# Local attention written out over 32 tiles, with a new order on every engine and the squares on GpSimd

**Profile.** How to read it: one execution, slowest core, us unless ns; L and a number is a source line. 1 busy time by engine, 2 the same in 40 slices (tenths; PEclk the granted TensorE clock), 3 DMA queues, 4 the chain that set the end, 5 groups by cost and what they waited for, 6 DMA issues and landing times. The chain is left out here.

```text
span 2403.8 us, 43534 instructions
## 1 busy us (share of the span) xinstructions
PE 2169.8 (90%) x16033; PEld 1786.3 (74%) x16033; DVE 1778.7 (74%) x3023; ACT 1659.3 (69%) x4087; POOL 1016.5 (42%) x702
## 2 busy tenths in 40 slices
PE   5799999999999999999999758988887988888877
PEld 2599999999999999999999716766663566666634
DVE  3777777777787777777777568778775587777855
ACT  2477777777777777777777527888883378888832
POOL 3344444444444444444444334344441044444410
PEclk9799999999999999999999879899997998999978
DMA  5000001000011000110001121011110011011100
GB/s 171 19 17 14 15 19 27 17 15 14 14 25 25 13 19 15 25 22 16 14 14 26 21 92 28 22 26 25 23 26 5 1 27 26 22 26 23 25 5 35
DMA packets 97270, 60.81 MB, mean 25 GB/s; under 512 B 71426, under 2 KB 80044, under 8 KB 96564
## 3 DMA queue, kind: packets, MB, share of 16 engines
q1 hardware_dynamic: 97140, 59.08, 10.3%
HBM read 34.16 MB, written 6.55 MB: 17 GB/s over the span
## 5 line engine op out<-in xcount | busy, mean ns | idle before, releaser
L788 DVE TENSOR_TENSOR plA<-turned,phA 128x512 fp32r<-128x512 f32 (+3 forms) x512 | 285.1, 583 | 244.1 <-ACT phA L698 242.8
L684 ACT ACTIVATE p32A<-scA,nm 128x896 f32<-128x896 f32 (+3 forms) x257 | 245.7, 956 | 223.4 <-DVE nm L775 222.6
L846 POOL TENSOR_TENSOR qh<-qf,zero 128x512 fp32r<-128x512 f32 x130 | 135.3, 1041 | 610.5 <-DVE qf L748 610.5
L1337 POOL TENSOR_TENSOR pb_l<-pb_l,rs_l 128x512 f32<-128x512 f32 x128 | 157.5, 1230 | 377.0 <-DVE rs_l L1285 377.0
L698 ACT ACTIVATE phA<-turned 128x512 fp32r<-128x512 f32 (+3 forms) x512 | 251.3, 517 | 70.5 <-PE turned L538 70.5
L775 DVE TENSOR_REDUCE nm<-scA 128x1 f32<-128x896 f32 (+3 forms) x257 | 261.1, 1016 | 9.2 <-PE scA L526 9.2
L538 PE MATMUL turned<-ident,p32A 128*128 128x128 f32 x1664 | 243.9, 275 | 0.0
L1167 ACT ACTIVATE pb_l<-s_ps_l,nm_l,r_l 128x128 f32<-128x128 f32 x512 | 226.9, 459 | 0.0
L550 PE MATMUL po<-phA,vhl 128*128 128x256 f32 (+1 forms) x902 | 220.8, 283 | 0.0
L551 PE MATMUL po<-plA,vhl 128*128 128x256 f32 (+1 forms) x902 | 213.6, 282 | 0.0
L538 PEld LDWEIGHTS turned<-ident,p32A 128*128 128x128 f32 x1664 | 181.4, 141 | 16.9 <-issue 16.9
(11 more groups left out here) (216 smaller groups left out, 6370.7 us busy)
## 6 DMA issues: line engine op xcount, KB each, us to landing
vs_l<-v_l SPq DMA_DIRECT2D x140, 128.0 KB, 2.3
rb<-denominators SPq DMA_DIRECT2D x64, 256.0 KB, 4.1
split_weights<-whl SPq DMA_DIRECT2D x2, 2048.0 KB, 7.0
wts<-split_weights SPq DMA_DIRECT2D x10, 384.0 KB, 4.1
X<-in_xT_dram SPq DMA_DIRECT2D x1, 2048.0 KB
tab_of<-in_rot_dram SPq DMA_DIRECT2D x2, 1024.0 KB
out_dram<-X SPq DMA_DIRECT2D x4, 512.0 KB
w<-in_qkv_dram SPq DMA_DIRECT2D x1, 1536.0 KB, 7.3
```

Source lines behind the costliest of these rows:

```text
L684: act.activation(p32[s][u % 2][:, 0:w], sc[s][:, 0:w], ACT.Exp, bias=nm[:, s, u % 2:u % 2 + 1], accum_out=den[:, e, t:t + 1]).then_inc(exp ...
L788: dve.tensor_tensor(half_block(pl, t, j0, j1), src, half_block(ph, t, j0, j1).bitcast(F32), ALU.subtract).then_inc(pl_ready, 1)
```

**Starting point.**

| | before |
|---|---|
| median of 3 runs | 2406.57 us (2406.15 to 2411.63) |
| the profiled execution | 2405.91 us, span 2403.8 us |
| granted TensorE clock, mean over the span | 0.954 |
| busy over the span | PE 90%, DVE 74%, ACT 69%, POOL 42% |
| busy from 1700 to 1750 us (local attention, layer 0) | PE 43.5, DVE 39.7, ACT 43.7, POOL 24.1 of 50 us |
| from 1500 to 1750 us: PE waits at L1077 (`ta_ps`) for POOL's L1337 | 25.5 us in 19 waits |
| from 1500 to 1750 us: DVE waits at L1291 for PE's L1099 | 39.0 us in 23 waits |
| from 1500 to 1750 us: ACT waits at L1202 for PE's L1077 (`tb_ps`) | 33.5 us in 22 waits |

**Computes.**

```python
h = shift_token(x)                       # x: 4 x 1024 tokens of 128
q, k, v = jnp.split(h @ wqkv, 3, axis=-1)    # 8 heads of 64 each
q = l2norm(q) * qs
k = l2norm(k) * ksc
q, k = rotary_xpos(q, k)                 # q*cos*scale + rotate_half(q)*sin*scale, k with 1/scale
o = local_attention(q, k, v)             # window of 64 queries against its own and the previous 64 keys
x = x + o @ wo
...
sim = jnp.where(mask, -big, einsum('bhwid,bhwjd->bhwij', 8 * q, k)); attn = softmax(sim)
```

**Modification.** All loops of the local attention are written out over the tiles by Python (`ROUNDS`, 39 rounds; a call whose tile isn't real emits nothing), the hand-written prologues go, and each engine gets one order of calls for every round. The square of q and k moves from ScalarE (`ACT.Square`) to GpSimd (a product of `qk` with itself). Buffers stay as they were. The waits that protect a buffer are now written at the operation that overwrites it. Cut to its core, and without TensorE's waits:

```diff
-    NIT = NT // X
+    ROUNDS = range(-5, NT + 2)
...
         @block.sync
-            with sp.Fori(0, NIT) as it:
-                for x in range(X):
-                    sp.wait_ge(oT_ready, it * X + x + 2)
-                    shift_v(x + 3)
+            for t in range(NT):
+                x = t % X
+                sp.wait_ge(v_copied, t + 1)
+                if t >= 3:
+                    sp.wait_ge(o_ready, t - 2)
+                sp.dma_start(vs[64:P, x, :], v[0:64, x, :]).then_inc(v_shifted[x], 16)
+                if t < NT - 1:
+                    sp.dma_start(vs[0:64, (x + 1) % X, :], v[64:P, x, :]).then_inc(v_shifted[x], 16)
...
         @block.tensor
-                    project_qk((x + 1) % 2)
-                    project_v((x + 1) % 2)
-                    scores(0, nxt, mask)
-                    turn_probs(0)
-                    product()
-                    scores(1, nxt, mask)
-                    turn_probs(1)
-                    turn(0, x % 2)
-                    turn(1, x % 2)
-                    outputs(x)
+            for i in ROUNDS:
+                outputs(i - 1)
+                scores(0, i + 1)
+                turn_probs(0, i)
+                scores(1, i + 1)
+                product(i - 1)
+                turn_probs(1, i)
+                project_qk(i + 4)
+                project_v(i + 4)
+                turn(1, i + 2)
+                turn(0, i + 2)
...
         @block.scalar
-                    exps(0, t, x)
-                    norms(x + 2, t + 3)
-                    take_oT(t + 1)
-                    exps(1, t, x)
-                    copy_qk(t + 4, (x + 1) % 2)
-                    square(t + 4, (x + 1) % 2)
-                    take_v(t + 4, x + 3)
-                    take_pT(0, t)
-                    take_pT(1, t)
-                    take_qT(t + 3)
-                    take_kT(t + 3, x + 2)
+            for i in ROUNDS:
+                exps(0, i)
+                take_kT(i + 1)
+                take_qT(i + 1)
+                exps(1, i)
+                take_oT(i - 1)
+                copy_qk(i + 3)
+                norms(i + 2)
+                take_pT(0, i)
+                take_v(i + 3)
+                take_pT(1, i)
...
         @block.vector
-                    rotate(t + 3, x % 2)
-                    reciprocal(0, t)
-                    normalise_k(x + 2, t + 3)
-                    maxima(0, t + 1, (x + 1) % X)
-                    reciprocal(1, t)
-                    add_to_z(zoff(it, x - 1), t)
-                    split_tile(zoff(it, x + 4), x % 2, t + 5)
-                    maxima(1, t + 1, (x + 1) % X)
-                    squares(t + 4)
-                    turn_cos(tile_in_batch(it, x + 3), t + 4, (x + 1) % 2)
+            for i in ROUNDS:
+                turn_cos(i + 2)
+                reciprocal(0, i)
+                split_tile(i + 5)
+                squares(i + 2)
+                reciprocal(1, i)
+                rotate(i + 2)
+                maxima(0, i + 1)
+                carry_halo(i + 1)
+                normalise_k(i + 2)
+                maxima(1, i + 1)
+                add_to_z(i - 1)
...
         @block.gpsimd
-                    normalise(0, t)
-                    normalise(1, t)
-                    pool.wait_ge(qk_copied, t + 4)
-                    pool.wait_ge(turned, t + 3)
-                    turn_sin(tile_in_batch(it, x + 3), (x + 1) % 2)
+            def square(t):
...
+                pool.wait_ge(qk_copied, t + 1)
+                if t >= 1:
+                    pool.wait_ge(summed, t)
+                pool.tensor_tensor(sq[:, :, :], qk[:, t % 2, :, :], qk[:, t % 2, :, :], ALU.mult).then_inc(sq_ready, 1)
...
+            for i in ROUNDS:
+                square(i + 2)
+                turn_sin(i + 2)
+                normalise(0, i)
+                normalise(1, i)
```

More of the change, by code:

```diff
@@ L1004, in add_local_attention, with zoff @@
         block = ctx.enter_context(nc.Block())
[L1006 to L1015, removed]
+        def zoff(t):
+            return (t // TILES) * ZW + P * (t % TILES)
         def table(a, T, d):
@@ L1033, in _ @@
[L1033 to L1036, removed]
-            with sp.Fori(0, NIT) as it:
-                for x in range(X):
-                    sp.wait_ge(oT_ready, it * X + x + 2)
-                    shift_v(x + 3)
-            for x in range(X):
-                sp.wait_ge(v_shifted[x], 32 * (NIT + (1 if x < 3 else 0)))
+            sp.wait_ge(ready, 1)
+            for t in range(NT):
[6 more added lines that the diff above has]
+                    sp.dma_start(vs[0:64, (x + 1) % X, :], v[64:P, x, :]).then_inc(v_shifted[x], 16)
@@ L1044, in _, with three, project_qk @@
         @block.tensor
         def _(pe):
-            def project_qk(ring):
-                zh, zl = zt[:, ring, 0, :], zt[:, ring, 1, :]
+            def three(out, zh, zl, w):
+                pe.matmul(out, zh, wh[:, w], start=True, stop=False)
+                pe.matmul(out, zh, wl[:, w], start=False, stop=False)
+                return pe.matmul(out, zl, wh[:, w], start=False, stop=True)
+            def project_qk(t):
+                if not real(t):
+                    return
+                pe.wait_ge(zt_ready, t + 1)
+                if t >= 1:
+                    pe.wait_ge(qk_copied, t)
@@ L1048, in project_qk @@
                 for n in range(2):
[L1049 to L1052, removed]
+                    mm = three(qk_ps[:, n, :], zt[:, t % 2, 0, :], zt[:, t % 2, 1, :], slice(CH * n, CH * n + CH))
                 mm.then_inc(qk_ready, 1)
[L1055 to L1060, removed]
@@ L1062, in scores, with project_v @@
-            def scores(e, x, mask):
-                pe.matmul(s_ps[:, e, :], m.identb[:, :], mask, start=True, stop=True)
+            def project_v(t):
+                if not real(t):
+                    return
+                if t >= 1:
+                    pe.wait_ge(v_copied, t)
+                three(v_ps[:, :], zt[:, t % 2, 0, :], zt[:, t % 2, 1, :], slice(2 * CH, 3 * CH)).then_inc(v_ready, 1)
+            def scores(e, t):
+                if not real(t):
+                    return
+                x = t % X
+                pe.wait_ge(qT_ready, t + 1)
+                pe.wait_ge(kT_ready, t + 1)
+                if x == 0 and t:
+                    pe.wait_ge(halo, t // X)
+                if t >= 1:
+                    pe.wait_ge(exp_done[e], t)
+                pe.matmul(s_ps[:, e, :], m.identb[:, :], m.lmask[:, 0 if t % TILES == 0 else 1, :], start=True, stop=True)
@@ L1072, in scores, with turn_probs @@
                 mm.then_inc(s_ready[e], 1)
-            def turn_probs(e):
+            def turn_probs(e, t):
+                if not real(t):
+                    return
+                pe.wait_ge(pn_ready[e], t + 1)
+                if t < NT - 1:
+                    pe.wait_ge((qT_ready, kT_ready)[e], t + 2)
+                else:
+                    pe.wait_ge(pt_copied[e], t)
                 bank = (ta_ps, tb_ps)[e]
@@ L1078, in turn_probs, with turn, outputs @@
                 mm.then_inc(pt_ready[e], 1)
-            def turn(n, ring):
+            def turn(n, t):
+                if not real(t):
+                    return
+                pe.wait_ge((turned, rot_ready)[n], t + 1)
+                if t >= 2:
+                    pe.wait_ge(pt_copied[n], t - 1)
+                elif t == 1:
+                    pe.wait_ge((qT_ready, kT_ready)[n], 1)
                 bank, signal = ((ta_ps, tq_ready), (tb_ps, tk_ready))[n]
                 for q in range(NP):
-                    mm = pe.transpose(bank[:, P * q:P * q + P], t1[:, ring, n, P * q:P * q + P], m.ident[:, :])
+                    mm = pe.transpose(bank[:, P * q:P * q + P], t1[:, t % 2, n, P * q:P * q + P], m.ident[:, :])
                 mm.then_inc(signal, 1)
-            def outputs(x):
+            def outputs(t):
+                if not real(t):
+                    return
+                x = t % X
+                for e in range(2):
+                    pe.wait_ge(pt_copied[e], t + 1)
+                pe.wait_ge(v_shifted[x], 32 * (t // X) + (32 if t < NT - 1 else 16))
+                if t >= 1:
+                    pe.wait_ge(z_done, t)
                 for q in range(NP):
@@ L1095, in outputs, with product @@
                 mm.then_inc(o_ready, 1)
-            def product():
+            def product(t):
+                if not real(t):
+                    return
+                pe.wait_ge(oT_ready, t + 1)
                 for q in range(NP):
@@ L1158, in _, with exps @@
-            pe.wait_ge(oT_ready, NT + 1)
-            product()
+            pe.wait_ge(ready, 1)
+            for i in ROUNDS:
[9 more added lines that the diff above has]
+                turn(0, i + 2)
         @block.scalar
         def _(act):
-            def exps(e, t, ring):
+            def exps(e, t):
+                if not real(t):
+                    return
@@ L1164, in exps @@
```

(221 more changed lines are left out.)

91 lines of the change are left out of this document (4 added, 87 removed).

**Forecast.** GpSimd's and VectorE's mutually exclusive SBUF-only work was to bound the tile: 10.3 us plus about 0.6 us of waits, 10.95 us; 64 x (10.95 - 10.67) = +18 us, from 2406.6 to 2424 us, 8 in 10 between 2360 and 2475 us.

**Outcome.** The edit saved 1.6% of the run time.

| | before | changed |
|---|---|---|
| median | 2406.36 us (4 runs, 2402.18 to 2411.63) | 2368.53 us (4 runs, 2366.18 to 2372.18) |
| ratio | 1 | 0.9843 (95% interval 0.9819 to 0.9867) |
| profiled execution, its span | 2405.91, 2403.8 us | 2366.68, 2364.9 us |
| granted TensorE clock, mean | 0.954 | 0.959 |
| local attention, first split to the next layer norm's first subtraction, layer 0 and 1 | 378.0, 375.4 us | 359.3, 354.0 us |

The kernel became 1.6% faster where 0.7% slower was forecast. The whole gain lies in the two local attentions: 18.7 and 21.4 us by the fifth line. The last line says that nearly all of it lies between the first and the last tile and not in what comes ahead of them.

The account below looks back on a forecast made before the run.

Parts of the forecast that it names:

- filling the pipeline and leaving the loops: Start and end of the local attention's tile loops: their effect on the time was put at zero.
- the forecast for this part was +18 us: Both local attention layers: 64 x (10.95 - 10.67) = +18 us, from 2406.6 to 2424 us.
- a tile would take 10.95 us: Changed local attention tile: 10.3 us before any wait plus about 0.6 us more, 10.95 us.
- The 10.3 us of work that reads and writes SBUF alone: Changed tile: SBUF-only work of GpSimd, 6.7 us, and VectorE, 3.6 us, summed to 10.3 us; before, 8.2 us.
- the 0.6 us of waits: Changed tile: operations waiting for the other engine's, and second normalisation for a late reciprocal, add about 0.6 us.
- operations of GpSimd and VectorE on SBUF alone shut each other out: Local attention tile: GpSimd and VectorE don't run SBUF-only operations side by side; this decides the new tile, 10.3 us before waits.
- the pair of operations: VectorE's k product, 0.69 us, takes 1.43 us when started inside GpSimd's normalisation, ending 0.69 us after it would be free.
- TensorE and ScalarE have about 9 us of work a tile: Local attention tile: TensorE's or ScalarE's own work is roughly 9 us, below the 10.3 us sum.
- a tile before takes 10.67 us: Local attention before the change: 33 squares start over 341.4 us, so a tile takes 10.67 us.
- The rival named: Cosine product and rotation run beside GpSimd, TensorE's wait is hidden: tile about 9.7 us, 2344 us; faster by over 0.3%: 0.30.

**Why the prediction was wrong.**

The main cause of the measured gain is that the code is written out and that the loops' spare tiles are gone: the old orders, written out without the three tiles that the loops made beyond the last, already run at 0.9823 of the kernel before, 43 us less. The new orders gain another 79 us, but the square on GpSimd, the one part that the forecast was built on, costs 84 us and takes all of that away. The chain of runs, as ratios to the kernel before and in us of 2406, with the length of the two local attentions in each kernel's trace (first split to the next layer norm's first subtraction, both layers added):

| step | ratio | step's share | two local attentions |
|---|---|---|---|
| kernel before | 1 | | 753.4 us |
| its loops written out, nothing else | 0.9881 | -28.6 us | 724.2 us |
| and the three spare tiles of each layer left out | 0.9823 | -14.0 us | 710.8 us |
| and the new orders, square on ScalarE | 0.9494 | -79.2 us | 627.3 us |
| and the square on GpSimd: the change | 0.9843 | +84.0 us | 713.3 us |

The sum is -37.8 us, the measured difference. The first and last ratio come from measurements made apart from the three between them, and the kernel before itself took 2406, 2417 and 2404 us in three measurements; the last column, which leaves out what lies ahead of the attention, gives the steps as -29.2, -13.4, -83.5 and +86.0 us.

- **That filling the pipeline and leaving the loops change nothing: this is the step that failed.** It was put at zero and was 43 us. Writing the old orders out alone gave 28.6 us, and leaving out the tiles beyond the last gave 14.0 us more; the source shows the latter without a trace, as the loops call the projection of tile t + 3 in every turn up to t = 31. Against the old orders written out with no spare tiles, the new orders and the square on GpSimd together cost 4.8 us by the ratios (0.9843 less 0.9823), where the forecast for this part was +18 us. The two intervals overlap, so even the sign of these 4.8 us isn't shown.
- **That a tile would take 10.95 us: too high, the second step that failed.** Four tiles take 42.0 us, 10.50 each. The 10.3 us of work that reads and writes SBUF alone, GpSimd's and VectorE's added up, were near; the 0.6 us of waits added to them by following the orders once were 0.2. The term was 0.45 us too large, 29 us over 64 tiles. With 10.50 us in it, the forecast's own sum, 64 x (10.50 - 10.67), gives -11 us; the other 27 us of the measured 38 are outside it, in what was put at zero and in the tile before, which between the first and the last normalisation took 10.8 us in the mean (335.3 us over 31) and not 10.67.
- **That operations of GpSimd and VectorE on SBUF alone shut each other out, and that this makes the new tile: right in the main, and too wide.** An ordinary tile of the changed kernel is 10.41 us, of which VectorE stands 3.27 us held up; with the square back on ScalarE it is 8.89 us with 1.76 us held up; the difference of the tiles, 1.52, is that of the hold-ups, 1.51. A product of the same size that nobody reads, on GpSimd beside a square on ScalarE, brought the time back to the changed kernel's (ratio 0.9852 against 0.9843). Too wide, because a reciprocal of VectorE with its one input in SBUF took its usual 0.16 us inside a sine product of GpSimd. The Trainium skill, page "SBUF — State Buffer", section "Who interferes with whom", says that a VectorE instruction with two SBUF inputs contends with a GpSimd instruction that reads SBUF and not with one that only writes. The traces agree: a 128x4 product took 1.14 us beside the square and 0.16 us beside a memset. The same section of the Trainium skill says that copies of VectorE in a two-port mode contend with GpSimd too; a copy of 128x256 took 1.96 us beside a memset and 0.28 us without. With a memset of nearly the same length in the product's place the ratio was 0.9758, so that some 64 of the 84 us remain without the reading: through that copy, and through the sine products, which then fall on VectorE's cosine product, cast and subtraction.
- **How the pair of operations was read from which this rule came: 0.14 us off.** VectorE's product of 1.43 us ends at 1618.77 us and GpSimd's normalisation at 1618.22, so it ends 0.55 us after, and not 0.69. That the one waits for the other stands.
- **That TensorE and ScalarE have about 9 us of work a tile: right for TensorE.** With the square back on ScalarE a tile takes 9.07 us in the mean, and TensorE, VectorE and ScalarE are busy for 47.5, 48.8 and 48.2 of 50 us: 8.6 us a tile for TensorE, and 8.7 for ScalarE with the square. In the changed kernel, without it, ScalarE is busy for some 38 of 50 us, 8 us a tile.
- **That a tile before takes 10.67 us: a mixture.** An undisturbed tile took 10.44 us; the rest is spells of TensorE at its lower clock, each of which came after a wait of 1.3 us or more for GpSimd, though not every such wait brought one (nine of 22). Five useless products in that wait removed the spells and made the kernel before faster, 2395.65 against 2416.64 us (ratio 0.9924). The Trainium skill, page "TensorE: Matmul & The Clock Gate", section "What's actually happening", says that activity is what releases the throttle; more work on TensorE, less time, agrees with it. Writing out removed the spells too: the longest of the regular waits is then 1.18 us. Of the 28.6 us that writing out gave, some 18 us (0.76% of 2406) are thus the clock, and about 10 us the shorter tile (the two ratios differ by 0.0043, or 10 us; 62 times 10.44 less 10.25 is 12).
- **The rival named, that the long products run beside GpSimd and time falls to 2344 us: not what happened.** The cosine product took 1.77 us beside a sine product, for 1.23, and a normalisation that started inside the rotation took 1.93 us for 1.04.

What stays open: why the written-out tile is 0.19 us shorter was not taken apart (turns of the loop, or indices computed in registers); which of the orders, TensorE's, ScalarE's or VectorE's, brings the 79 us was not tried either; the square's own place on ScalarE (in a gap where ScalarE had waited 1.4 us for TensorE) is part of those 79 us; and why the clock fell after some of the long waits and not after others isn't known.

**What to carry to other kernels.**

When a rewrite changes several things, price each against the kernel that has the others: here one part gained 79 us and another gave 84 us back, and the net of 38 us showed neither. Before moving work from ScalarE to GpSimd, add up what VectorE and GpSimd do with SBUF inputs; once that sum nears the length of a tile, GpSimd's free time can't be used, however idle its row looks. The sum is only a floor: with a memset on GpSimd in the square's place it was 8.2 us (4.6 of GpSimd and 3.6 of VectorE), and the tile still took 9.79 us and every fourth one 11.27. So look as well at which operations of VectorE the moved work pushes GpSimd's others onto. And read the loop's bounds: tiles past the end, the loop itself, and waits of 1.3 us and more after which TensorE's clock can fall cost 43 us here, with no operation of the real tiles changed.

**What the runs showed of the hardware.**

- The hold-up goes by operation and not by size: VectorE's product of 128x4 took 1.14 us behind GpSimd's square, against 0.16 free, while a reciprocal of 128x4 took 0.16 us inside a sine product.
- Beside a memset of GpSimd, VectorE's two-input product was not held up (0.16 us), but its SBUF copy of 128x256 was (1.96 us against 0.28).
- TensorE's clock fell to the lower level after nine of the 22 waits of 1.31 to 2.14 us in the steady parts of the two layers, and after no shorter one there (the others that reached 1 us were of 1.05 to 1.12). After a wait of 1.44 us it stayed down for about 7 us with TensorE busy throughout. Tiles beside such a spell took up to 12.5 us for 10.4. Adding five products of 128x512 a tile made the kernel 21 us faster.
- A hardware loop with four tiles in its body cost 0.19 us a tile against the same orders written out, its register-computed indices included.
